# Sorting edges into slots: 192 columns placed by TensorE and 128 scattered, in place of 168 and 152

## The edit

`PE_COLS`, the number of columns that TensorE places, is 192 in place of 168, and so 128 columns are scattered in place of 152. A scatter also waits, from n = 3 on, until TensorE has finished the same share of its columns: scatter number n waits for `n * 192 // 128 // 4` counts of `tile_placed`, which TensorE raises after each four columns.

```diff
-PE_COLS = 168
+PE_COLS = 192
 PARTS = 5
 SHOTS, UPDATE = 9, 4
...
-def scatter_edges(pool, first, edge_pos, rec, slots_dram, slots, scattered):
+def placed_before(n):
+
+    return n * PE_COLS // (EC - PE_COLS) // UPDATE
+
+
+def scatter_edges(pool, first, edge_pos, rec, slots_dram, slots, scattered, tile_placed):
 
 
     for n, c in enumerate(range(first, EC)):
         i, u = n // 16, n // 8 % 2
+        if placed_before(n):
+            pool.wait_ge(tile_placed, placed_before(n))
         if n % 8 == 0 and i:
             pool.wait_ge(scattered[u], 128 * i)
         pool.indirect_dma_start(
...
-            scatter_edges(pool, PE_COLS, pos3, k.rec, k.slots3_dram, P * NT, scattered)
+            scatter_edges(pool, PE_COLS, pos3, k.rec, k.slots3_dram, P * NT, scattered, tile_placed)
```

## What the kernel has to compute

```python
edge_index = jnp.stack([src, dst], axis=0)
x = _layernorm(x + L0(x, wc, wn, bias, edge_index))   # alpha + mean of beta over edges
x = _layernorm(x + L1(x, edge_index, ...))            # attention over edges, two layers
x = _layernorm(x + L2(x, edge_index, edge_weight, W, b))
x = _layernorm(x + L3(x, edge_index, edge_attr_128, ...))

# of L0:
alpha = x @ wc
beta = x @ wn
src, dst = (edge_index[0], edge_index[1])
sums = jax.ops.segment_sum(beta[dst], src, num_segments=x.shape[0])
counts = jax.ops.segment_sum(jnp.ones_like(src, dtype=beta.dtype), src, num_segments=x.shape[0])
return alpha + sums / counts[:, None] + bias
```

## The kernel as it stood

| what | value |
|---|---|
| median of 3 runs | 2643.17 us (2640.12 to 2648.11) |
| profiled execution, its own time | 2649.03 us |
| span of the profiled execution | 2647.3 us |
| TensorE matmul busy | 2424.7 us (92%) |
| VectorE busy | 2054.7 us (78%) |
| ScalarE busy | 1713.0 us (65%) |
| GpSimd busy | 1034.0 us (39%) |
| granted TensorE clock, mean | 0.96 |
| the placing matmuls (line 572), 840 | 156.9 us, 339 ns each |
| the scatters (line 207), 152 | 155.2 us, 1021 ns each |

### One profiled run, no edit

How to read it: one execution, slowest core, us unless ns; L and a number is a source line. 1 busy time by engine, 2 the same in 40 slices (tenths; PEclk the granted TensorE clock), 3 DMA queues, 4 the chain that set the end, 5 groups by cost and what they waited for, 6 DMA issues and landing times. The chain is left out here.

```text
span 2647.3 us, 44495 instructions
## 1 busy us (share of the span) xinstructions
PE 2424.7 (92%) x12731; PEld 1926.6 (73%) x12731; DVE 2054.7 (78%) x4101; ACT 1713.0 (65%) x3755; POOL 1034.0 (39%) x975
## 2 busy tenths in 40 slices
PE   6999799998998999999999998798999999986887
PEld 3777455556798999758899994366777777765776
DVE  8789799998547888655588883856999999865757
ACT  1889788886626777523577771233999999835560
POOL 1776100005315555300355641115777777600312
PEclk9999899999999999999999999899999999987989
DMA  2004000003244554303555562124787777812101
GB/s 93 3 3 125 12 0 0 0 0 100 103 174 126 138 128 118 100 32 139 130 131 139 142 77 71 48 76 150 239 239 239 236 239 239 196 52 68 48 9 39
DMA packets 122225, 278.10 MB, mean 105 GB/s; under 512 B 24039, under 2 KB 38314, under 8 KB 122094
## 3 DMA queue, kind: packets, MB, share of 16 engines
q1 hardware_dynamic: 77806, 160.73, 19.1%
q0 software_dynamic: 44288, 115.70, 17.7%
HBM read 208.80 MB, written 59.43 MB: 101 GB/s over the span
## 5 line engine op out<-in xcount | busy, mean ns | idle before, releaser
L795 POOL DMA_INDIRECT feature_rows<-in_edge_attr,ids x352 | 332.4, 944 | 255.3 <-ACT p L1415 160.7
L2100 POOL DMA_INDIRECT x_got<-table_dram,src_idx x352 | 375.0, 1065 | 110.0 <-issue 82.6
L1460 DVE TENSOR_TENSOR pt_low<-bank,pt_high 128x640 fp32r<-128x640 f32 x320 | 262.8, 822 | 52.7 <-ACT pt_high L1423 51.3
L743 ACT ACTIVATE hot_rest<-hot_dst,slot_w 128x128 bf16<-128x128 bf16 x864 | 272.9, 399 | 42.7 <-DVE hot_dst L693 42.7
L1423 ACT CAST pt_high<-bank 128x640 fp32r<-128x640 f32 x320 | 220.4, 689 | 113.9 <-PE bank L1374 113.7
L2244 DVE TENSOR_TENSOR msg<-bank,x_got 128x512 f32<-128x512 f32 x352 | 236.6, 683 | 46.0 <-DMA x_got<-table_dram,src_idx 16.2
L1454 DVE CUSTOM_DVE_ANT_0 p<-bank,log_counts 128x1254 f32<-128x1254 f32 x160 | 232.7, 1455 | 13.9 <-PE bank L1357 13.9
L1374 PE MATMUL bank<-ident,p 128*128 128x128 f32 x1600 | 228.7, 275 | 2.4 <-DVE pt_low L1460 2.4
L1415 ACT ACTIVATE p<-p,bound 128x1254 f32<-128x1254 f32 x160 | 215.5, 1347 | 8.7 <-DVE bound L1454 8.7
L1385 PE MATMUL bank<-pt_high,val 128*128 128x256 f32 x800 | 212.4, 300 | 0.9 <-DVE agg_t L1466 0.9
L2224 DVE SCALAR_TENSOR_TENSOR msg_low<-msg,msg_high 128x512 fp32r<-128x512 f32 x308 | 209.3, 680 | 0.0
(11 more groups left out here) (435 smaller groups left out, 6196.1 us busy)
## 6 DMA issues: line engine op xcount, KB each, us to landing
features_dram<-feature_rows SPq DMA_DIRECT2D x88, 256.0 KB, 2.6
edge_got<-features_dram SPq DMA_DIRECT2D x88, 256.0 KB
qk_dram<-qk_high SPq DMA_DIRECT2D x16, 640.0 KB, 2.9
qk_dram<-qk_low SPq DMA_DIRECT2D x16, 640.0 KB, 4.2
keys<-qk_dram SPq DMA_DIRECT2D x32, 320.0 KB, 4.6
queries<-qk_dram SPq DMA_DIRECT2D x32, 320.0 KB, 6.8
queries_low<-qk_dram SPq DMA_DIRECT2D x32, 320.0 KB, 8.5
acc_a<-zeros SPq DMA_DIRECT2D x1, 6400.0 KB
```

The source lines that it names most:

```text
L743: last = act.activation(hot_rest[:, u, j, q, :], hot_dst[:, u, :, j], ACT.Copy, scale=k.slot_w[:, 1 + q, bass.ds(tile0 + j, 1)])
L795: pool.indirect_dma_start(out=rows[:, g % FRING, j * ED:(j + 1) * ED], out_offset=None, in_=self.a.edge_attr_128, in_offset=bass.IndirectO ...
L1460: dve.tensor_tensor(p_low[:, made % 3, :, columns], unit(2 * n + u).rearrange("p (j n) -> p j n", n=P), p_high[:, made % 3, :, columns].bi ...
L2100: pool.indirect_dma_start(out=xg[:, g % XRING, j, :], out_offset=None, in_=k.table_dram, in_offset=bass.IndirectOffsetOnAxis(ap=k.src_idx[ ...
```

## Measured

The edit cost 0.93% of the run time.

With 192 columns placed the kernel took 2668.73 us (2667.04 to 2673.27, 8 runs) against 2646.04 us of the kernel before in the same comparison (8 runs): 22.7 us more, a ratio of 1.0093 with a 95% interval from 1.0081 to 1.0105. It is slower by 0.9%, clear of the noise and inside the predicted range.

A forecast was written before the change was run, and what follows sets the result against it. The prediction took the sort's placing, with the scatters tied to it by the waits, as the bound: 24 columns at 1.0 us delay the merging by 21.8 us. 2643.2 + 21.8 gives about 2665 us, 2658 to 2671 with 8 chances in 10.

The forecast's parts named there:

- The balance: Sort of the edges: last placing matmul starts at 275.2 us, scatters end at 275.1, so shortening one path alone gains nothing.
- The price of a column: Last stretch, 240 to 277 us: 1.0 us a column, pace set by ScalarE; 24 columns more cost about 24 us.
- 0.9 us for TensorE alone: Last stretch of the sort: TensorE alone would need about 0.9 us a column, 0.95 at most.
- The waits: End of the sort: last two scatters wait for 188 of 192 columns; last starts at 296.8, merging 21.8 us later.
- What follows the merge: After the sort: small VectorE operations and edge matrices need the merged slots, so the 21.8 us stay in full.
- The rival that didn't come: In the sort: fewer, paced scatters interfere less, columns 12% faster, time near 2643 us; within 0.3% 0.05, faster 0.03.
- the reason given against it: Between 90 and 120 us: TensorE busy 29.51 of 30 us, leaving no room for columns 12% faster.

## Looking back

### Why the prediction was right

The forecast was slower by about 22 us, 2665 us; measured were 2668.73 us, 22.7 us above the kernel before.

**Main cause.** Placing by TensorE and scattering by GpSimd run side by side and the merge of the slots needs both. The change lengthened the placing: 24 more columns make its last matmul start at 299.7 us in place of 275.2, 24.5 us later. With the new waits taken out it still starts at 299.1, and the kernel takes 2664.54 us, 1.0083 times the kernel before. The 24 scatters saved bring nothing: without the waits the last scatter starts at 242.9 us, and GpSimd then stands idle for 55.7 us until the placing is over.

**The balance.** The prediction called the two paths balanced to the microsecond, since before the change the last placing matmul started at 275.2 us and the last scatter at 275.1. At the merge they were not: a read-back follows the scatters, and VectorE waited 4.57 us for it with the placing done. So the placing had 4.57 us to spare, which is why, without the waits, a placing 23.9 us longer (299.1 in place of 275.2) moved the merge by only 19.4 us (300.69 in place of 281.29). The sum did not suffer, because it ran through the last scatter, which the new waits hold to the placing's end.

**The price of a column.** The prediction took 1.0 us for each of the 24 columns, set by ScalarE and not by TensorE. Measured were 1.02. That ScalarE sets it was shown by leaving out one of its 3.5 products per column, from column 18 on and without the waits: between 240 and 277 us the columns then went at 0.86 us in place of 1.02, and the placing ended 13.8 us earlier in all. The prediction's 0.9 us for TensorE alone was slightly high, since 0.86 is what TensorE and VectorE together allowed.

**The waits.** The prediction let the last two scatters wait for 188 of 192 columns and start at 295.5 and 296.8. They started at 296.71 and 297.99, so the last scatter was 1.2 us later than forecast; the read-back was issued at 300.14 in place of 298.9, and the merge began 23.1 us later in place of 21.8. The prediction was right that the merge would hang on the scatters and not on the placing. What the waits cost here is small, because the placing is late anyway: the edge matrices began 3.5 us later with them than without, in one execution of each kernel, and the medians show no difference. With 168 columns, where the placing is not late, the waits alone took the last scatter's start from 275.1 to 292.6 and the kernel to 1.0068 times the time before. The prediction didn't price the waits apart from the count, and had no need to, but they would have made a balanced kernel slower by themselves.

**What follows the merge.** The prediction said that all that follows needs the merged slots and so absorbs nothing. The edge matrices began at 312.43 us in place of 289.34, and from there to the end both kernels take the same time within 0.7 us (2357.27 and 2357.96). Most of the distance between 2665 and 2668.73, 2.9 of 3.7 us, is the base: the prediction added to 2643.17 us, the median of three runs, and the kernel before took 2646.04 us in the eight runs of the comparison.

**The rival that didn't come.** The way to the other side was that fewer and paced scatters interfere less, so that all columns go faster. They did not: the first 168 columns, 840 matmuls, were started by 275.3 us, as before the change (275.2). But the reason given against it, that TensorE was busy 29.51 of 30 us between 90 and 120 us and so had no room, does not hold. With one product of ScalarE left out TensorE did 146 matmuls in these 30 us in place of 134. The conclusion was right and its reason was not.

On the view of the scatters: the page "Perfetto Trace Analysis" of the Trainium skill (section "Summary: the profiler window per engine type") says that the span of a DMA which GpSimd generates ends with the writing of its descriptors and hides the movement of the data. The trace agrees: a scatter's span is 0.98 us, yet the read-back, which waits for the data, was issued 2.15 us after the last scatter's start (2.11 before the change).

### What to carry to other kernels

When two paths run side by side and meet, compare them where they meet, with all that follows each of them, and not at the start of their last instructions. Here the path of the scatters was 4.57 us the longer one, so moving 24 columns, at 1.02 us each, lost; moving about two might have gained some 2 us (an estimate: a column takes 1.28 us from the one path and adds 1.02 us to the other), which no run tried and which would lie within the spread of the runs.

A unit of work is best made cheaper by the engine that sets its pace. In the last stretch a column on TensorE's path was priced by ScalarE, which prepares its operands, and one product less per column took it from 1.02 to 0.86 us. Even so the kernel with 192 columns, no waits and this product left out took 2646.21 us, 1.0013 times the kernel before: no gain. A high busy share does not say which engine sets the pace, as TensorE's 29.51 of 30 us shows; taking work from one engine does.

A wait that paces one path by the other's progress is safe only if the paced path can catch up. With 168 columns the scatters, at 1.28 us each, could not, and carried their delay to the end.

### What was not expected of the hardware

Running back to back, a scatter costs 1.28 us from start to start, 0.98 us of span and 0.30 us of gap, and this pace didn't get better when scatters had been held back: with 168 columns and the waits, the last 39 of them ran at that pace, one after the other, to 292.6 us.

The zero fill of the accumulators takes nearly all of the DMA engines (share 0.98, 269 GB/s between 210 and 240 us). While it runs, the scatters of the kernel before stand still for 8.54 us at one place, before the 114th of them:

```profile
215.25 0.97 POOL L207 DMA_INDIRECT slots_dram<-rec,pos  x1 [0.30 <-issue]
224.77 0.99 POOL L207 DMA_INDIRECT slots_dram<-rec,pos  x1 [8.54 <-issue]
```

The hole is there in every kernel, always before the 114th scatter: 7.14 us with 128 scatters and no waits, 7.01 us with ScalarE's product left out as well, and 6.24 us with 152 scatters and waits, where the 114th comes at 242.56 us. In the kernel after the change, with 128 scatters and waits, the 114th comes after the fill, at 279.50 us, with the DMA engines nearly idle (share 0.01 between 277 and 280 us), and the hole is 2.17 us long:

```profile
276.24 1.08 POOL L214 DMA_INDIRECT slots_dram<-rec,pos  x1 [1.72 <-PE bank L579]
279.50 0.98 POOL L214 DMA_INDIRECT slots_dram<-rec,pos  x1 [2.17 <-issue]
```

So it goes with the number of scatters issued and not with the fill alone. Nor is it the kernel's own wait for earlier scatters, which stands before every eighth one and so before the 113th. That the fill makes the hole longer is an inference from the four longer ones; no run left the fill out, and what causes the hole stays open. In the kernel before it lay on the scatters' path, whose read-back released the merge.
